# Attention and ternary feed-forward on eight cores: q's first weight halves loaded by ScalarE, fewer warm-up matmuls, new orders of work

## The chip, the cores and the metric

The kernel runs on the eight cores of one Trainium2 chip, each core with its own quarter of the query rows of one of two batches; no core waits for another. The metric is the device time of the slowest core in microseconds. A core has TensorE (matmuls), VectorE, ScalarE, GpSimd and SyncE, each with a list of instructions of its own that it works off in order; they wait for each other by semaphores.

## The reference

```python
def layernorm(x):                       # the first one has no gamma and beta
    return (x - mean) / sqrt(var + 1e-5)

x = x + attention(layernorm(x))         # x: 2 x 1024 x 256, 16 heads of 128
#   q, k, v = x W_Q, x W_K, x W_V ; causal softmax(q k / sqrt(128)) v ; out = sum over heads of z W_O
x = x + layernorm(layernorm(x), gamma, beta) @ ternary(W).T + bias
#   ternary(W) = clip(round(W / (mean|W| + 1e-5)), -1, 1)
```

Everything is in 32-bit floats.

## The kernel before

A core computes 256 query rows against the 1,024 rows of its batch. Rows come in pairs of 128-row tiles: `x0` to `x3` are the four pairs of the batch, `x4` is the pair of the core's own rows. The heads go in four groups of four (G is 0 to 3 below). k and v are never formed: for each head the queries are projected twice, first by W_Q (`("q", pair, G)`, into `qT`), then by W_K (`("qk", k, G)`, into `qk`), and the scores are these times the normalised rows themselves (`("s", g, G)`, eight tiles of 32 query rows by 4 heads, each with as many key columns as the causal mask leaves it). The probabilities times the normalised rows give `u`, then `z` by W_V and `o` by W_O.

To keep 32-bit accuracy with fast matmuls, every operand is split into a high part (ScalarE: a copy into the shorter type) and a low part (what is left: VectorE for what comes out of TensorE, GpSimd for weights and for the rows `xn`), and each product is three matmuls: high by high, low by high, high by low. So a weight that has landed goes through ScalarE (`high_weights`, L925) and GpSimd (`low_weights`, L567), and a tile in the PSUM ring of four banks through ScalarE (L979) and VectorE (L1065, L1067: `take`).

The order of everything is written out in tables, one for each engine: `TENSOR`, `SCALAR`, `VECTOR`, `GPSIMD` and `SYNC`. `("warm", n)` in `TENSOR` is n matmuls of 128 columns on an identity matrix, whose results nothing reads. `("x", p)` is the transpose of a row pair (TensorE, L664), then its split (ScalarE, VectorE). `("stat", p)` is the mean and variance of a pair (VectorE, L1033 and L1037, after its landing), `("std", p)` the inverse deviation (two small activations of ScalarE, L931 and L937), `("rstd", p)` the shift (VectorE, L1043), `("rows", p)` the normalised rows: VectorE (L1049) for x4 and the first other pair, GpSimd (L586) for the other three. `("mask",)` (VectorE, L994) makes the one block of the causal mask that differs between cores from the `positions` input, 128 rows of 129 floats (64.5 KB); the first `("max", ...)`, the row maximum of a score tile, waits for it.

Loads come out of one array, `stream`, in which each load has a block in the order of issue; `blocks(D)` lays it out from the tables. All loads are issued by SyncE: x4, x1, the two halves of q for group 0 (256 KB each), a half of k, x0, x2, the other half of k, x3, the positions, then v, o (512 KB each) and the later groups. A half of q is two runs of 1 KB in each partition of `wq_raw`; the other halves and the x pairs are one run of 2 KB.

At the start ScalarE loads its table (L951), waits for two constants and makes one small activation (L956); then comes its table of work.

Of the kernel before, what the change touches and what calls it, by code (L numbers as in the profile page):

```python
# [53 lines left out]
)  # L54
SCALAR = (
# [8 lines left out]
    ("u", 1, 1, 0), ("exp", 4, 1), ("qk", 0, 2), ("exp", 7, 1), ("hip", 0, 1, 1), ("hip", 0, 0, 1), ("u", 1, 0, 0),
    ("qk", 2, 2), ("qk", 3, 2), ("qk", 1, 2), ("zhi", 1, 0), ("high", "k", 3), ("q", 1, 3), ("exp", 2, 2),
    ("zhi", 0, 0), ("q", 0, 3), ("hip", 1, 2, 1), ("exp", 1, 2), ("high", "v", 1), ("hip", 1, 0, 1),
    ("hip", 1, 3, 1), ("exp", 4, 2), ("exp", 5, 2), ("hip", 1, 1, 1), ("u", 0, 0, 1), ("high", "o", 1),
    ("exp", 0, 2), ("exp", 6, 2), ("exp", 3, 2), ("u", 0, 1, 1), ("exp", 7, 2), ("u", 1, 0, 1), ("qk", 3, 3),
# [7 lines left out]
)  # L76
VECTOR = (
    ("stat", 4), ("stat", 1), ("rows", 4), ("rows", 1), ("x", 4), ("x", 1), ("stat", 0), ("stat", 2), ("rstd", 0),
    ("q", 1, 0), ("q", 0, 0), ("rstd", 2), ("stat", 3), ("qk", 3, 0), ("qk", 2, 0), ("rstd", 3), ("x", 0),
    ("qk", 0, 0), ("qk", 1, 0), ("x", 2), ("mask",), ("max", 1, 0), ("x", 3), ("max", 5, 0), ("flip", 5, 0),  # L80
    ("max", 7, 0), ("max", 6, 0), ("flip", 7, 0), ("max", 0, 0), ("q", 0, 1), ("flip", 6, 0), ("max", 3, 0),
    ("q", 1, 1), ("max", 4, 0), ("t", 0, 0), ("max", 2, 0), ("flip", 4, 0), ("t", 2, 0), ("qk", 0, 1), ("inv", 0),
    ("qk", 1, 1), ("qk", 2, 1), ("qk", 3, 1), ("q", 0, 2), ("q", 1, 2), ("t", 1, 0), ("max", 3, 1), ("max", 2, 1),
    ("flip", 3, 1), ("flip", 2, 1), ("max", 0, 1), ("flip", 0, 1), ("u", 0, 0, 0), ("max", 1, 1), ("u", 0, 1, 0),
    ("flip", 1, 1), ("max", 5, 1), ("wabs",), ("max", 6, 1), ("flip", 5, 1), ("flip", 6, 1), ("u", 1, 1, 0),
    ("max", 4, 1), ("flip", 4, 1), ("max", 7, 1), ("qk", 0, 2), ("flip", 7, 1), ("inv", 1), ("u", 1, 0, 0),
    ("qk", 2, 2), ("qk", 3, 2), ("z", 1, 0), ("qk", 1, 2), ("zlo", 1, 0), ("q", 1, 3), ("max", 2, 2), ("z", 0, 0),
    ("flip", 2, 2), ("zlo", 0, 0), ("max", 1, 2), ("q", 0, 3), ("flip", 1, 2), ("max", 4, 2), ("max", 5, 2),
    ("o", 0), ("flip", 4, 2), ("flip", 5, 2), ("max", 0, 2), ("u", 0, 0, 1), ("flip", 0, 2), ("max", 6, 2),
    ("max", 3, 2), ("flip", 6, 2), ("flip", 3, 2), ("u", 0, 1, 1), ("max", 7, 2), ("flip", 7, 2), ("inv", 2),  # L90
    ("u", 1, 0, 1), ("qk", 3, 3), ("u", 1, 1, 1), ("qk", 0, 3), ("z", 0, 1), ("qk", 1, 3), ("qk", 2, 3), ("z", 1, 1),
    ("max", 1, 3), ("flip", 1, 3), ("max", 3, 3), ("max", 2, 3), ("u", 0, 1, 2), ("flip", 3, 3), ("flip", 2, 3),
    ("wsum",), ("max", 0, 3), ("u", 0, 0, 2), ("flip", 0, 3), ("max", 5, 3), ("max", 4, 3), ("flip", 5, 3),
# [5 lines left out]
)  # L99
GPSIMD = (  # L100
    ("clear", 1), ("low", "q", 0, 1), ("low", "q", 0, 0), ("low", "k", 0, 1), ("xnh", 1), ("rows", 0),
    ("low", "k", 0, 0), ("rows", 2), ("rows", 3), ("xn", 1), ("xnh", 2), ("xn", 2), ("xnh", 0), ("low", "q", 1),
    ("low", "k", 1), ("xn", 0), ("split", "v", 0), ("low", "q", 2), ("xnh", 3), ("xn", 3), ("low", "o", 0),
    ("low", "k", 2), ("clear", 0), ("low", "q", 3), ("lop", 1, 1, 0), ("lop", 1, 2, 0), ("lop", 1, 3, 0),
    ("lop", 1, 0, 0), ("beta",), ("lop", 0, 1, 1), ("lop", 0, 0, 1), ("low", "k", 3), ("lop", 1, 2, 1),
    ("low", "v", 1), ("lop", 1, 0, 1), ("lop", 1, 1, 1), ("lop", 1, 3, 1), ("low", "o", 1), ("lop", 0, 0, 2),
    ("lop", 0, 1, 2), ("zlo", 0, 1), ("low", "v", 2), ("lop", 1, 2, 2), ("lop", 1, 0, 2), ("lop", 1, 1, 2),
    ("lop", 1, 3, 2), ("zlo", 1, 1), ("tern",), ("lop", 0, 0, 3), ("lop", 0, 1, 3), ("low", "o", 2),
    ("lop", 1, 1, 3), ("zlo", 0, 2), ("lop", 1, 0, 3), ("low", "v", 3), ("low", "o", 3), ("zlo", 1, 2),
    ("zlo", 0, 3), ("bias", 1), ("bias", 0),  # L110
# [1098 lines left out]
```

## Time and profile before

| | us |
|---|---|
| median of 3 runs | 176.37 (176.0 to 177.13) |
| the profiled execution's own time | 176.0 |
| its span, slowest core (core 5) | 174.1 |
| TensorE busy in the span | 167.0 (96%) |
| VectorE, ScalarE, GpSimd busy | 103.5, 98.8, 115.1 |

The span goes from the first to the last instruction of the slowest core; the run's time has 1.9 us more around it. TensorE's share is that of a pipelined engine whose matmuls overlap, so 96% says that it hardly ever stands idle, not that it runs at its peak. PE in the rows below is TensorE's matmuls, PEld its weight loads, DVE VectorE, ACT ScalarE, POOL GpSimd and SPq the DMA issues of SyncE.

### The profile page before, as it was taken

The numbers are of one execution on the slowest core, as the hardware profiler recorded it, in microseconds if no ns is written. First come the engines' busy times: TensorE is split into PE (matmuls) and PEld (weight loads), VectorE is DVE, ScalarE is ACT, GpSimd is POOL, SyncE is SP. The second block draws the span as 40 slices with busy tenths as digits, with TensorE's granted clock in tenths as the row PEclk, the third lists the DMA queues.
The fourth block names the chain that finished last, engine by engine and source line by source line (L and its number), as shares of the span: only waits on it lengthen the run. The fifth ranks groups of instructions, "written<-read, shape, count | busy, mean of one in ns | idle before, by whom it ended". The sixth has DMA issues, their size and how long they took to land.

```text
span 174.1 us, 3101 instructions; the slowest of 8 cores (173.2 to 174.1 us)
## 1 busy us (share of the span) xinstructions
PE 167.0 (96%) x1110; PEld 153.8 (88%) x1110; DVE 103.5 (59%) x219; ACT 98.8 (57%) x182; POOL 115.1 (66%) x80
## 2 busy tenths in 40 slices
PE   5997999999999999999999999999999999999982
PEld 5996879999998988999988889999988999889971
DVE  2579976896667474876567543746711465312584
ACT  3388776698884147669645244787433459411231
POOL 5269999999998005557995023999996458960230
PEclk9999999999999999999999999999999999999999
DMA  6997306279926970798402643996343334300001
GB/s 136 286 277 233 112 2 188 80 239 209 228 46 190 305 187 4 169 211 210 128 9 64 171 106 83 211 211 216 113 108 76 72 77 137 120 0 0 0 4 60
DMA packets 13071, 22.97 MB, mean 132 GB/s; under 512 B 5632, under 2 KB 6656, under 8 KB 13056
## 3 DMA queue, kind: packets, MB, share of 16 engines
q1 hardware_dynamic: 13056, 22.77, 48.9%
q8 instruction: 9, 0.15, 0.4%
q14 instruction: 6, 0.05, 0.1%
HBM read 12.26 MB, written 0.28 MB: 72 GB/s over the span
## 4 chain that ended last, share of the span: by engine, by line
PE 88%; DVE 8%; ACT 1%; issue 1%; POOL 0%; DVEq 0%; POOLq 0%
PE ring L670 53%; PE scores L670 28%; PE scores L886 4%; PE ring L745 2%; DVE qk L1065 1%; DVE stats L1033 1%; DVE xT L1065 1%; DVE qT L1067 1%; DVE mask L994 1%; DVE own_norm L1105 1%; DVE acc L1098 1%; PE ring L875 1%; DVE shift L1043 1%; DVE mv L1037 0%; ACT ownT L979 0%
## 5 line engine op out<-in xcount | busy, mean ns | idle before, releaser
L560 POOL TENSOR_TENSOR pT<-pT 128x1024 fp32r<-128x1024 f32 (+1 forms) x20 | 46.6, 2352 | 29.8 <-ACT pT L919 29.8
L670 PE MATMUL scores<-xT,qk 128*128 128x512 f32 (+3 forms) x288 | 55.2, 344 | 0.2 <-ACT turn L911 0.2
L670 PE MATMUL ring<-pT,xn 128*128 128x512 f32 (+3 forms) x288 | 54.3, 344 | 0.0
L670 PEld LDWEIGHTS ring<-pT,xn 128*128 128x128 f32 x288 | 47.7, 188 | 6.4
L670 PEld LDWEIGHTS scores<-xT,qk 128*128 128x128 f32 x288 | 46.2, 189 | 5.3 <-issue 0.3
L1004 DVE CUSTOM_DVE_ANT_0 scores<-scores,mask 128x256 f32<-128x256 f32 (+7 forms) x32 | 24.4, 764 | 15.8 <-PE scores L670 15.1
L911 ACT ACTIVATE turn<-scores,negmax 128x256 f32<-128x256 f32 (+7 forms) x30 | 21.5, 719 | 19.6 <-DVE negmax L1004 19.3
L1065 DVE TENSOR_TENSOR uT<-ring,uT 128x512 fp32r<-128x512 f32 x16 | 11.0, 688 | 25.9 <-ACT uT L979 25.9
L1017 DVE STREAM_TRANSPOSE turn<-turn 128x768 f32<-128x768 f32 (+7 forms) x26 | 20.0, 780 | 7.4 <-ACT turn L911 7.2
L979 ACT ACTIVATE uT<-ring 128x512 fp32r<-128x512 f32 x16 | 9.5, 595 | 24.2 <-PE ring L670 24.1
L919 ACT ACTIVATE pT<-pT 128x1024 fp32r<-128x1024 f32 (+1 forms) x20 | 20.4, 1032 | 0.5 <-DMA pT<-turn 0.5
L670 PE MATMUL ring<-qT,wk_s 128*128 128x256 f32 x96 | 13.8, 288 | 1.1 <-DVE qT L1067 1.1
L670 PEld LDWEIGHTS ring<-qT,wk_s 128*128 128x128 f32 x96 | 12.3, 190 | 1.6 <-DVE qT L1067 1.3
L567 POOL TENSOR_TENSOR wq_s<-wq_raw,wq_s 128x1024 fp32r<-128x1024 f32 (+1 forms) x5 | 9.8, 1961 | 5.5 <-ACT wq_s L925 5.3
L670 PE MATMUL ring<-ownT,wq_s 128*128 128x256 f32 x96 | 12.6, 284 | 0.0
L670 PE MATMUL ring<-uT,wv_s 128*128 128x256 f32 x96 | 12.6, 284 | 0.0
L979 ACT ACTIVATE qk<-ring 128x512 fp32r<-128x512 f32 x16 | 9.5, 600 | 5.3 <-PE ring L670 4.8
L670 PEld LDWEIGHTS ring<-ownT,wq_s 128*128 128x128 f32 x96 | 12.0, 191 | 0.1
L670 PEld LDWEIGHTS ring<-uT,wv_s 128*128 128x128 f32 x96 | 12.0, 192 | 0.0
L567 POOL TENSOR_TENSOR wk_s<-wk_raw,wk_s 128x1024 fp32r<-128x1024 f32 (+1 forms) x5 | 9.8, 1965 | 2.9 <-ACT wk_s L925 2.8
L1065 DVE TENSOR_TENSOR qk<-ring,qk 128x512 fp32r<-128x512 f32 x16 | 10.6, 684 | 1.6 <-ACT qk L979 1.3
L886 PE MATMUL scores<-ident_b 128*128 128x128 bf16 x83 | 7.5, 273 | 1.9 <-POOL ident_b L543 1.9
(111 smaller groups left out, 195.3 us busy)
## 6 DMA issues: line engine op xcount, KB each, us to landing
pT<-turn SPq DMA_DIRECT2D x48, 128.0 KB, 2.3
...
keys_raw<-in_stream SPq DMA_DIRECT2D x4, 256.0 KB, 5.2
```

The costliest lines, as they stand in the source:

```text
L560: pool.tensor_tensor(chunk(half, LO, c, G), f32(chunk(half, LO, c, G)), f32(chunk(half, HI, c, G)), ALU.subtract).then_inc(plo_ready, 1)
L567: pool.tensor_tensor(lo, raw, f32(hi), ALU.subtract).then_inc(w_ready[which] if pair is None else w_half[which][pair], 1)
L670: mm = pe.matmul(dst, stationary(a), moving(m), start=(first and i == 0), stop=(last and i == len(kinds) - 1), skip_group_check=True)
L745: mm = pe.transpose(dst[:, at * P:(at + 1) * P], tile, ident[:, :])
L875: mm = pe.matmul(dst[:, at:at + D], affine_r[:, a, x, kd:kd + 1].broadcast_to([P, P]), wf_s[:, kd, :], start=(at == 0 and i == 0), stop=(i ...
L886: pe.matmul(scores[:, 1, BANK:BANK + P], ident_b[:, :], ident_b[:, :], start=True, stop=True)
L911: act.activation(where, columns, ACT.Exp, bias=negmax[:, n % 2:n % 2 + 1], scale=-1.0, accum_out=rowsum[:, G, g:g + 1]).then_inc(probs_rea ...
L919: act.activation(chunk(half, HI, c, G), f32(chunk(half, LO, c, G)), ACT.Copy).then_inc(phi_ready, 1)
L979: ins = act.activation(hi, src, ACT.Copy, scale=1.0 if scale is None else scale)
L1004: dve.tensor_tensor_reduce(out=tile, in0=tile, in1=mask[:, S - granule_end(g):S], scale=-1.0, scalar=FAR, op0=ALU.add, op1=ALU.min, accum_ ...
L1017: dve.transpose(turned_probs(g), turned_probs(g)).then_inc(flip_ready, 1)
L1065: ins = dve.tensor_tensor(lo, src, f32(hi), ALU.subtract)
```

## The change

- ScalarE issues the two loads of q's halves for group 0, ahead of everything in its table of work and so behind its table load and its first activation. SyncE no longer does.
- These two halves lie in `wq_raw` one after the other (`raw_part`), so that each is one run of 2 KB in each partition; the splits read them there.
- 40 warm-up matmuls in front instead of 70, and the group of 6 behind x2 is gone.
- SyncE loads x4, the positions, x0, x2, a half of k, x1, the other half of k, x3, v, o.
- All five tables are ordered anew. x0 takes the place of x1 as the first pair of the batch, normalised by VectorE; pair 0 of q's heads comes before pair 1; v's first weights are split by ScalarE and GpSimd and o's by GpSimd alone, where it was the other way round. At the end the two tiles of output rows change places.

The core of the diff (of the tables, the first lines and SyncE's):

```diff
 TENSOR = (
-    ("warm", 70), ("x", 4), ("warm", 7, 1), ("x", 1), ("q", 1, 0), ("q", 0, 0), ("qk", 3, 0), ("qk", 2, 0), ("x", 0),
-    ("qk", 0, 0), ("qk", 1, 0), ("x", 2), ("warm", 6, 2), ("x", 3), ("s", 1, 0), ("s", 5, 0), ("s", 7, 0),
+    ("warm", 40), ("x", 4), ("warm", 7, 1), ("x", 0), ("q", 0, 0), ("q", 1, 0), ("qk", 0, 0), ("qk", 1, 0),
+    ("qk", 2, 0), ("qk", 3, 0), ("x", 2), ("x", 1), ("x", 3), ("s", 1, 0), ("s", 5, 0), ("s", 7, 0), ("s", 6, 0),
...
 SYNC = (
-    ("x", 4), ("x", 1), ("load", "q", 0, 1), ("load", "q", 0, 0), ("load", "k", 0, 1), ("x", 0), ("x", 2),
-    ("load", "k", 0, 0), ("x", 3), ("pos",), ("load", "v", 0), ("load", "o", 0), ("load", "q", 1), ("load", "k", 1),
+    ("x", 4), ("pos",), ("x", 0), ("x", 2), ("load", "k", 0, 0), ("x", 1),
+    ("load", "k", 0, 1), ("x", 3), ("load", "v", 0), ("load", "o", 0), ("load", "q", 1), ("load", "k", 1),
...
-    for item in SYNC:
+    for item in (*SYNC[:2], *SCALAR[:2], *SYNC[2:]):
...
-            raw = weight_part(RAW[which], which, pair)
+            raw = raw_part(which, pair)
...
+        def raw_part(which, pair):
+
+            if which == "q" and pair is not None:
+                return wq_raw[:, pair, :].rearrange("p (k c) -> p k c", k=KD)
+            return weight_part(RAW[which], which, pair)
```

What the new tables do on the engines that wait or are waited for at the front. Names are the program's: `acc` holds the rows of x4, `own_norm` the same normalised, `keys_raw` the rows of x0 to x3, `mv` means and variances.

VectorE, the start of the program up to the first normalised rows, before:

```order
L1033 BN_STATS stats<-acc 128x6 x2
L1037 BN_AGGR mv<-stats 128x2 x2
L1033 BN_STATS stats<-keys_raw 128x6 x2
L1037 BN_AGGR mv<-stats 128x2 x2
L1049 TENSOR_SCALAR own_norm<-acc,mv,rstd 128x256 x2
L1049 TENSOR_SCALAR keys_raw<-keys_raw,mv,rstd 128x256 x2
```

And now, from the same instruction on:

```order
L1042 BN_STATS stats<-acc 128x6 x2
L1046 BN_AGGR mv<-stats 128x2 x2
L1002 TENSOR_SCALAR mask<-positions 128x128
L1042 BN_STATS stats<-keys_raw 128x6 x2
L1046 BN_AGGR mv<-stats 128x2 x2
L1058 TENSOR_SCALAR own_norm<-acc,mv,rstd 128x256 x2
L1058 TENSOR_SCALAR keys_raw<-keys_raw,mv,rstd 128x256 x2
```

The mask has moved from behind the x tiles to the second place; the statistics in front of `own_norm` are those of x0 instead of x1.

VectorE, right behind these rows, up to the low halves of qT, before:

```order
L1065 TENSOR_TENSOR ownT<-ring,ownT 128x512
L1065 TENSOR_TENSOR xT<-ring,xT 128x2x256
L1033 BN_STATS stats<-keys_raw 128x6 x2
L1037 BN_AGGR mv<-stats 128x2 x2
L1033 BN_STATS stats<-keys_raw 128x6 x2
L1037 BN_AGGR mv<-stats 128x2 x2
L1043 SCALAR_TENSOR_TENSOR shift<-mv,rstd 128x2
L1067 SCALAR_TENSOR_TENSOR qT<-ring,qT 128x512 x2
```

And now:

```order
L1042 BN_STATS stats<-keys_raw 128x6 x2
L1046 BN_AGGR mv<-stats 128x2 x2
L1074 TENSOR_TENSOR ownT<-ring,ownT 128x512
L1074 TENSOR_TENSOR xT<-ring,xT 128x2x256
L1042 BN_STATS stats<-keys_raw 128x6 x2
L1046 BN_AGGR mv<-stats 128x2 x2
L1052 SCALAR_TENSOR_TENSOR shift<-mv,rstd 128x2
L1076 SCALAR_TENSOR_TENSOR qT<-ring,qT 128x512
L1042 BN_STATS stats<-keys_raw 128x6 x2
L1046 BN_AGGR mv<-stats 128x2 x2
L1052 SCALAR_TENSOR_TENSOR shift<-mv,rstd 128x2
L1076 SCALAR_TENSOR_TENSOR qT<-ring,qT 128x512
```

Two pairs' statistics stood between `xT` and the first qT, and the second qT followed at once. Now the statistics of x2 stand ahead of `ownT`, those of x1 ahead of the first qT, and those of x3 between the two qT.

ScalarE, from its table load to the splits of the first qk, before:

```order
L951 ACT_TABLE_LOAD
L956 ACTIVATE consts<-consts 128x1
L931 ACTIVATE rstd<-mv,consts 128x2
L937 ACTIVATE rstd<-rstd,consts 128x2
L931 ACTIVATE rstd<-mv,consts 128x2
L937 ACTIVATE rstd<-rstd,consts 128x2
L925 ACTIVATE wq_s<-wq_raw 128x2x256
L979 ACTIVATE ownT<-ring 128x512
L925 ACTIVATE wq_s<-wq_raw 128x2x256
L979 ACTIVATE xT<-ring 128x2x256
L925 ACTIVATE wk_s<-wk_raw 128x512
```

And now, from the same instruction on:

```order
L959 ACT_TABLE_LOAD
L964 ACTIVATE consts<-consts 128x1
L349 DMA wq_raw<-in_stream 128x512 x2
L939 ACTIVATE rstd<-mv,consts 128x2
L945 ACTIVATE rstd<-rstd,consts 128x2
L939 ACTIVATE rstd<-mv,consts 128x2
L945 ACTIVATE rstd<-rstd,consts 128x2
L933 ACTIVATE wq_s<-wq_raw 128x2x256
L987 ACTIVATE ownT<-ring 128x512
L933 ACTIVATE wq_s<-wq_raw 128x2x256
L987 ACTIVATE xT<-ring 128x2x256
L933 ACTIVATE wk_s<-wk_raw 128x512
```

Only the two loads have come in here; they stand behind the first activation. What the rows read has changed: the second pair of `rstd` is x0's, and the weights are those of q's pair 0 first.

## Rows read from the trace of the kernel before

**Rows 1.** The chain that ended last, in order of time: start us, us, what.

```profile
1.87 6.48 PE scores L886 x70
...
13.59 1.20 DVE qT L1067 x2
...
19.62 1.06 DVE mask L994
...
22.09 5.43 PE scores L670 x24
...
166.79 1.45 PE ring L670 x12
```

**Rows 2.** Waits of TensorE: us in total, times, longest.

```profile
PE ring L670 <- DVE qT L1067: 1.1, 1, 1.1
...
PE scores L670 <- ACT turn L911: 0.2, 1, 0.2
```

**Rows 3.** Windows: stretch, us, busy of PE, PEld, DVE, ACT, POOL, then clock, DMA.

```profile
30.00:40.00 10.00, 10.00 (x75) 9.70 (x74) 8.78 (x20) 8.27 (x19) 9.84 (x6) 1.00 0.58 167
```

**Rows 4.** Order of time, 0 to 22 us: start, us, engine, line, operation [idle before].

```profile
0.72 0.39 SPq L479 DMA_DIRECT2D acc<-in_stream  x1
...
1.17 0.42 SPq L482 DMA_DIRECT2D keys_raw<-in_stream  x1
...
1.63 1.31 SPq L348 DMA_DIRECT2D wq_raw<-in_stream  x2
...
2.01 0.29 ACT L956 ACTIVATE consts<-consts 128x1 f32<-128x1 f32 x1
...
3.43 0.75 DVE L1033 BATCH_NORM_STATS2 stats<-acc 128x6 f32<-128x256 f32 x2 [2.40 <-DMA acc<-in_stream]
...
4.22 0.25 DVE L1037 BATCH_NORM_AGGREGATE mv<-stats 128x2 f32<-128x6 f32 x2
...
5.37 0.71 DVE L1049 TENSOR_SCALAR own_norm<-acc,mv,rstd 128x256 f32<-128x256 f32 x2
...
8.18 0.61 PE L664 MATMUL ring<-ident,own_norm 128*128 128x128 f32 x4
...
9.48 3.15 PE L670 MATMUL ring<-ownT,wq_s 128*128 128x256 f32 x24
...
18.86 3.07 PE L670 MATMUL scores<-xT,qk 128*128 128x256 f32 x18
```

**Rows 5.** Order of time near 19.5 us: VectorE's mask, GpSimd beside it.

```profile
19.53 1.05 POOL L576 TENSOR_TENSOR xn<-keys_raw,consts 128x512 fp32r<-128x512 f32 x1
19.54 1.13 DVE L994 TENSOR_SCALAR mask<-positions 128x128 bf16<-128x128 f32 x1
```

**Rows 6.** Windows of the warm-up line L886 alone, 4 to 6 us: core 0, core 5.

```profile
4.00:6.00 2.00, 2.00 (x31) 2.00 (x30) 1.00 0.89 170
...
4.00:6.00 2.00, 2.00 (x21) 2.00 (x20) 1.00 0.70 181
```

**Rows 7.** First DMA issues, core 5: KB, us from issue to landing.

```profile
acc<-in_stream SPq DMA_DIRECT2D x1, 256.0 KB, 2.7
...
keys_raw<-in_stream SPq DMA_DIRECT2D x1, 256.0 KB, 3.2
...
wq_raw<-in_stream SPq DMA_DIRECT2D x1, 256.0 KB, 4.2
```

**Rows 8.** ScalarE by line and shape, 6 to 24 us: busy us, mean ns.

```profile
L979 ACT ACTIVATE qk<-ring 128x512 fp32r<-128x512 f32 x4 | 2.4, 596 | 0.6 <-PE ring L670 0.5
...
L937 ACT ACTIVATE rstd<-rstd,consts 128x2 f32<-128x2 f32 x4 | 1.2, 296 | 0.1
```

**Rows 9.** GpSimd's normalisation of rows, 2 to 24 us, same columns.

```profile
L586 POOL TENSOR_SCALAR keys_raw<-keys_raw,rstd,shift 128x256 f32<-128x256 f32 x6 | 3.3, 556 | 0.2
```

**Rows 10.** The third DMA issue, core 4: KB, us from issue to landing.

```profile
wq_raw<-in_stream SPq DMA_DIRECT2D x1, 256.0 KB, 5.6
```

**Rows 11.** Cores: span and clock.

```profile
core 4: 173.9 us, clock 0.996
core 5: 174.1 us, clock 1.000
```

More of the change, by code:

```diff
@@ L64 @@
[L64 to L68, printed above, removed]
@@ L76 @@
+    ("zhi", 0, 3), ("zhi", 1, 3), ("xf", 0), ("std", 5), ("xf", 1), ("std", 6),
 )
 VECTOR = (
[L78 to L91, printed above, removed]
@@ L92 @@
-    ("max", 1, 3), ("flip", 1, 3), ("max", 3, 3), ("max", 2, 3), ("u", 0, 1, 2), ("flip", 3, 3), ("flip", 2, 3),
-    ("wsum",), ("max", 0, 3), ("u", 0, 0, 2), ("flip", 0, 3), ("max", 5, 3), ("max", 4, 3), ("flip", 5, 3),
[5 rows of a table removed]
+    ("stat", 4), ("mask",), ("stat", 0), ("rows", 4), ("rows", 0), ("stat", 2), ("x", 4), ("x", 0), ("stat", 1),
+    ("rstd", 2), ("q", 0, 0), ("stat", 3), ("rstd", 1), ("q", 1, 0), ("qk", 0, 0), ("rstd", 3), ("qk", 1, 0),
+    ("qk", 2, 0), ("qk", 3, 0), ("x", 2), ("x", 1), ("max", 1, 0), ("x", 3), ("max", 5, 0), ("flip", 5, 0),
@@ L99 @@
+    ("inv", 2), ("u", 1, 0, 1), ("qk", 1, 3), ("qk", 0, 3), ("qk", 3, 3), ("qk", 2, 3), ("o", 0), ("max", 1, 3),
+    ("z", 1, 1), ("flip", 1, 3), ("max", 3, 3), ("z", 0, 1), ("flip", 3, 3), ("max", 2, 3), ("max", 0, 3),
+    ("zlo", 0, 1), ("flip", 2, 3), ("flip", 0, 3), ("u", 0, 0, 2), ("max", 5, 3), ("u", 0, 1, 2), ("flip", 5, 3),
+    ("u", 1, 0, 2), ("max", 4, 3), ("flip", 4, 3), ("u", 1, 1, 2), ("wsum",), ("max", 7, 3), ("max", 6, 3),
[4 rows of a table added]
 )
 GPSIMD = (
-    ("clear", 1), ("low", "q", 0, 1), ("low", "q", 0, 0), ("low", "k", 0, 1), ("xnh", 1), ("rows", 0),
@@ L102 @@
[L102 to L110, printed above, removed]
+    ("clear", 1), ("low", "q", 0, 0), ("low", "q", 0, 1), ("low", "k", 0, 0), ("rows", 2), ("low", "k", 0, 1),
+    ("rows", 1), ("rows", 3), ("xnh", 0), ("xnh", 1), ("xn", 0), ("xn", 1), ("low", "q", 1), ("low", "k", 1),
@@ new lines @@
+    ("xnh", 2), ("xn", 2), ("xnh", 3), ("xn", 3), ("low", "q", 2), ("low", "v", 0), ("split", "o", 0),
+    ("low", "k", 2), ("clear", 0), ("low", "q", 3), ("lop", 1, 1, 0), ("lop", 1, 0, 0), ("lop", 1, 2, 0),
+    ("lop", 1, 3, 0), ("beta",), ("lop", 0, 0, 1), ("lop", 0, 1, 1), ("low", "k", 3), ("low", "v", 1),
+    ("lop", 1, 0, 1), ("lop", 1, 2, 1), ("lop", 1, 3, 1), ("lop", 1, 1, 1), ("zlo", 0, 0), ("lop", 0, 1, 2),
+    ("lop", 0, 0, 2), ("low", "o", 1), ("lop", 1, 3, 2), ("lop", 1, 0, 2), ("lop", 1, 1, 2), ("lop", 1, 2, 2),
@@ L111 @@
+    ("zlo", 1, 1), ("low", "v", 2), ("lop", 0, 0, 3), ("lop", 0, 1, 3), ("tern",), ("low", "o", 2), ("lop", 1, 1, 3),
+    ("zlo", 1, 2), ("lop", 1, 0, 3), ("zlo", 0, 2), ("low", "o", 3), ("low", "v", 3), ("zlo", 0, 3), ("bias", 0),
+    ("bias", 1),
 )
 SYNC = (
-    ("x", 4), ("x", 1), ("load", "q", 0, 1), ("load", "q", 0, 0), ("load", "k", 0, 1), ("x", 0), ("x", 2),
-    ("load", "k", 0, 0), ("x", 3), ("pos",), ("load", "v", 0), ("load", "o", 0), ("load", "q", 1), ("load", "k", 1),
-    ("load", "q", 2), ("load", "k", 2), ("load", "v", 1), ("load", "q", 3), ("wave", 1, 1, 0), ("wave", 1, 2, 0),
@@ L121 @@
-    ("wave", 0, 1, 3), ("wave", 0, 0, 3), ("wave", 0, 3, 3), ("wave", 0, 2, 3), ("wave", 1, 2, 3), ("wave", 1, 3, 3),
-    ("wave", 1, 1, 3), ("wave", 1, 0, 3), ("load", "o", 3), ("invout", 3), ("invin", 3), ("out", 1), ("out", 0),
+    ("x", 4), ("pos",), ("x", 0), ("x", 2), ("load", "k", 0, 0), ("x", 1),
+    ("load", "k", 0, 1), ("x", 3), ("load", "v", 0), ("load", "o", 0), ("load", "q", 1), ("load", "k", 1),
+    ("load", "q", 2), ("load", "k", 2), ("small",), ("load", "q", 3), ("wave", 1, 1, 0), ("wave", 1, 0, 0),
@@ L123 @@
+    ("wave", 0, 0, 3), ("wave", 0, 1, 3), ("wave", 0, 3, 3), ("load", "v", 3), ("wave", 1, 1, 3), ("wave", 1, 2, 3),
+    ("wave", 1, 3, 3), ("wave", 1, 0, 3), ("invout", 3), ("load", "o", 3), ("invin", 3), ("out", 0), ("out", 1),
 )
@@ L563, in low_weights @@
             def low_weights(which, G, pair=None):
-                raw, hi, lo = (weight_part(ap, which, pair) for ap in (RAW[which], parts_of(which, G)[:, HI], parts_of(which, G)[:, LO]))
+                raw = raw_part(which, pair)
+                hi, lo = (weight_part(parts_of(which, G)[:, part], which, pair) for part in (HI, LO))
                 pool.wait_ge(w_hi, weight_no[(which, G) if pair is None else (which, G, pair)])
@@ L923, in high_weights @@
                 wait_weights(act, which, G, pair)
-                raw, hi = (weight_part(ap, which, pair) for ap in (RAW[which], parts_of(which, G)[:, HI]))
+                raw, hi = raw_part(which, pair), weight_part(parts_of(which, G)[:, HI], which, pair)
                 act.activation(hi, raw, ACT.Copy).then_inc(w_hi, 1)
@@ L1019, in low_weights @@
             def low_weights(which, G, pair=None):
-                raw, hi, lo = (weight_part(ap, which, pair) for ap in (RAW[which], parts_of(which, G)[:, HI], parts_of(which, G)[:, LO]))
+                raw = raw_part(which, pair)
+                hi, lo = (weight_part(parts_of(which, G)[:, part], which, pair) for part in (HI, LO))
                 dve.wait_ge(w_hi, weight_no[(which, G) if pair is None else (which, G, pair)])
```

45 lines of the change are left out of this document (31 added, 14 removed), and 43 rows, old and new, of tables (SCALAR, TENSOR, VECTOR).

## The prediction

> **What bounds the kernel now.** I read the chain of waits first, then TensorE's own waits, then the first 22 us in order of time, then the landings. In the chain, 70 small warm-up matmuls fill TensorE from 1.87 us, the front of the program follows, and from 22.09 us every step up to the last projection that ends at 168.24 us is TensorE [rows 1]. TensorE's waits hold only two small entries after its first matmul that belong to the front: 1.1 us for VectorE's half of qT and 0.2 us for an exponential [rows 2]. A middle stretch shows 10.00 us busy of 10.00 [rows 3]. So the middle gives nothing back by reordering; the change keeps its matmuls (only warm-ups go: 30 of the first row, and 6 later) and can only add waits there. The time is decided by when TensorE gets from the start to its unbroken run, plus the end.
>
> The front of the profiled core has three limits in a row. The first tile (the block's own rows, "x4") is normalised by 6.08 us (5.37 + 0.71), but its transpose starts at 8.18, since the 70 warm-ups stand before it [rows 4, 1]. Then qT's low half stands behind two statistics and a shift on VectorE [rows 1, 2]. Then the mask stands before the first row maximum, 1.13 us [rows 5].
>
> **The change part by part.** All times are for the profiled core (176.0 us, of which 174.1 is the span and 1.9 lies around it; the median of the three runs is 176.37, 0.37 above it). I apply the sum to the median.
>
> *Start of x4.* Forty warm-ups instead of 70 end near 6.1 us (21 in 2 us, so about 0.1 us each, from 1.87 [rows 6]). So the warm-ups no longer hold x4; what is late next is VectorE, where the own rows' normalisation now stands behind the mask and behind the statistics of x0, and so behind x0's landing. Landings: the own rows at 0.72 + 2.7 = 3.4, the second 256 KB at 1.17 + 3.2 = 4.4, the third (a q half) at 1.63 + 4.2 = 5.8 [rows 4, 7]. A 256 KB transfer thus costs 1.0 to 1.4 in its turn. The positions (64.5 KB) now go second. A quarter of the cheaper price is 0.25; small pieces might cost them as much as a whole tile, 1.4: I take 0.3, by their size, and keep the rest in the range. x0 then lands at 3.4 + 0.3 + 1.0 = 4.7 if nothing shares the engines with it, and at up to 3.4 + 0.3 + 1.0 + 1.4 = 6.1 if q's first half shares them evenly. That half is issued by ScalarE after its first activation (2.01 to 2.30), 0.7 later than SyncE's 1.63 and 0.6 after x0's new issue near 1.7; no row shows how two queues share. I take the middle, 5.4. Mask: it needs the positions (near 4.0) and VectorE (free at 4.47), and costs up to the 1.13 of the row [rows 5], most of it before x0 lands; with the whole 1.13 the statistics start at 5.6, 0.2 late, with less they start on time, and that is what I take, GpSimd being idle then. Statistics 0.75 + 0.25, own rows 0.71 [rows 4]: 7.1, and x4 starts near 7.2. Gain 8.2 - 7.2 = 1.0.
>
> In the trace the mask ran from 19.54 to 20.67, and GpSimd's xn, which began 0.01 before it, ended at 20.58 [rows 5]. The Trainium skill (SBUF — State Buffer, "Who interferes with whom") says that some VectorE modes and a GpSimd operation take one pair of ports in turn, whole instruction by whole instruction; the trace agrees as far as these two rows go: the mask ended 0.09 after that operation. By that rule the mask costs the front nothing; by the row's whole length the sum would be 1.0 instead of 1.2.
>
> *From x4 to the first score tile.* Before: 8.18 to 18.86 (its first score matmul), 10.7 us [rows 4]. After, ScalarE's row of work is the chain: x4's transpose and split take 1.25 (transpose with its hand-over 0.65, split 0.60), then stand q's second half, x0, k's first half, the deviation of tile 2, q00, k's second half, q10, the deviation of tile 1, qk00, qk10, the deviation of tile 3. That is 8 at 0.60 and 3 at 2 x 0.296, 6.6 us [rows 8]; then a shift, two normalisations on GpSimd (2 x 0.556 [rows 9]) and x3's transpose, 1.8 in all. Sum 1.25 + 6.6 + 1.8 = 9.65, so the first score matmul is at 7.2 + 9.65 = 16.85. Gain 10.7 - 9.65 = 1.05, call it 1.0: it is the 1.1 us wait for qT that goes, since only one statistic now stands ahead of each qT on VectorE; what is late next is tile 3's normalisation. Bounds: nothing (another wait takes its place), and 2.0 if the four halves, issued as one run per partition, land early and ScalarE never waits.
>
> *From the first score tile to the run.* 0.2 us of the wait for the exponential goes with the mask; the second tile now waits for VectorE's x1 instead, whose split stands behind the four qk splits. I take 0.2 gain, bounds -0.3 and 0.2.
>
> *Middle and end.* GpSimd is the engine to fear in the middle (9.84 of 10.00 us in the stretch shown [rows 3]): its list up to the first probability splits holds the same work, and on TensorE two more score tiles and a qk job now stand before the weighted rows that need the last of them, so an earlier TensorE meets no later GpSimd. The end is the same list with the two row tiles exchanged. Both at 0; bounds 0 and +1.0 for the middle, as any of the moved jobs can meet a late partner and the run has no slack to hide it.
>
> *The slowest core.* The sum so far is 2.2 for this core. But all eight count. On core 4 the third transfer landed 5.6 after its issue, not 4.2 [rows 7, 10]: 1.4 later. Before, the warm-ups covered most of that for x4 (core 4's span is no longer than core 5's [rows 11]); now x4 hangs on a landing in that place. I subtract 1.0 of that, as x0 has x4 and the small positions ahead of it where that transfer had two whole tiles. Bounds 0 and 1.9.
>
> Sum: 1.0 + 1.0 + 0.2 - 1.0 = 1.2 us. 176.4 - 1.2 = 175.2.
>
> **Rivals.**
>
> *A: the landings are kind on every core.* x0 lands before 5 us everywhere and the halves, one piece per partition, come no later than before. For it: the second transfer landed at 4.4 on this core. Against it: core 4's third at 7.2. The 1.0 for the slowest core is not paid, and x4 may gain up to 0.7 more: 176.4 - 2.2 = 174.2, down to 173.5.
>
> *B: the loads only change places.* q's halves on a second queue take x0's turns, and are themselves later than before, since they wait for the activation that ends at 2.30. On core 4 x0 would land at about 7.2; with 1.7 for the statistics and the own rows x4 starts near 9.0, and the first score matmul near 18.7, where it is now. 176.4. For it: the halves are issued later than now. Against it: SyncE asks for x0 0.6 before ScalarE can ask for the first half. All loads are issued by SyncE so far, so no row decides it. The Trainium skill (DMA: Bandwidth & Descriptors, "Queues, rings and completion order") says that each DMA engine goes round between the queues that have work for it; by that rule x0 and the first q half finish together, at the 6.1 above on this core, and the sum would be 0.5 instead of 1.2.
>
> *C, the slower side: TensorE falls back to 1.2 GHz.* The first warm-ups run at the lower level: 21 in a stretch of 2 us on core 5, where core 0, already at 2.4 GHz in part of it, has 31 [rows 6]; cores rise at different moments. With 40 warm-ups TensorE is idle from about 6.1 (5.5 on a core that rose early) until x4 at 7.2 or later, and then works in pieces. If the clock does not rise, or falls again, the 24 q matmuls (3.15 us as a group before, a short wait included [rows 4]) cost about 2.9 more, of which ScalarE's chain hides about 1.0; with the 24 qk matmuls it is twice that. One such core is enough: +1.9 to +3.9 against the 1.2: 177.1 to 179, about 178.3. [...] Against it: the 1.1 us of idling for qT [rows 2] left TensorE at full speed behind it (24 matmuls in 5.43 us, most of them 512 columns wide, from 22.09 [rows 1]).
>
> **How the numbers follow.** Chances: forecast 0.36, A 0.25, B 0.22, C 0.17. 1% of 176.37 is 1.8 us, about what a measurement of this kernel can tell from no change. A lies beyond it (0.25), and of the forecast's own spread (0.3 to 2.4 gained) about a third (0.12): faster 0.37. Of C about 0.14 lies above 178.1: slower 0.14. The rest, 0.49, is within 1%. The range reaches from A's 173.6 to the near end of C, 177.2; the forecast alone would be 174.0 to 176.1.
>
> **What would show it.** Right: x4's transpose near 7.2 and not at the end of the warm-ups, TensorE's 1.1 us wait for qT gone, the first score matmul near 17 on a quick core and 18 on the slowest, and no new wait of TensorE after it. The step on x4 is wrong if the transpose comes before 6.7 or after 8.2; the landing term, if x0 lands more than 0.7 us from 5.4 on this core or the slowest core is not the one with late landings; C shows as a granted clock under 1.00, or q matmuls at twice their spacing, between 6 and 14 us. The forecast as a whole is wrong if the unbroken run starts earlier but the end does not follow: then a wait in the middle took it.

## The result, and the profile after

The changed kernel takes 178.13 us (median of 7 runs, 177.53 at the least), the kernel before 176.01 in the same comparison (7 runs); the ratio is 1.0098 [1.0078, 1.0118], 1.7 us slower. Runs in which the cores of a die were disturbed at a lower clock are left out of every ratio here; of these seven it is one, of 196.79 us, and the median of the other six is 177.91. The forecast was 175.2 with a range to 177.2: wrong in sign, and outside the range.

The chain that ended last, of the slowest core (core 2), in order of time (start us, us, what), from two stretches of it:

```profile
1.64 6.46 DMA keys_raw<-in_stream
...
9.83 1.12 PE ring L672 x4
...
12.55 3.86 PE ring L678 x24
...
18.39 1.22 PE ring L678 x8
...
21.19 2.82 PE scores L678 x18
...
168.47 1.45 PE ring L678 x12
```

It answers to [rows 1]. The chain no longer starts with warm-ups: it starts with the landing of x0. The wait of TensorE that has come in (total us, times, longest), where [rows 2] had 1.1 for qT:

```profile
PE ring L672 <- DVE own_norm L1058: 3.5, 1, 3.5
```

The same core in order of time (start, us, engine, line, operation [idle before]), to be held against [rows 4]:

```profile
1.97 0.41 ACTq L349 DMA_DIRECT2D wq_raw<-in_stream  x1
...
4.83 0.25 DVE L1002 TENSOR_SCALAR mask<-positions 128x128 bf16<-128x128 f32 x1
...
8.12 0.75 DVE L1042 BATCH_NORM_STATS2 stats<-keys_raw 128x6 f32<-128x256 f32 x2 [3.04 <-DMA keys_raw<-in_stream]
...
9.83 1.12 PE L672 MATMUL ring<-ident,own_norm 128*128 128x128 f32 x4 [3.51 <-DVE own_norm L1058]
...
12.20 4.20 PE L678 MATMUL ring<-ownT,wq_s 128*128 128x256 f32 x24
...
20.95 3.30 PE L678 MATMUL scores<-xT,qk 128*128 128x256 f32 x19
```

So between the two slowest cores: x4's transpose 1.65 later (9.83 against 8.18); from there to the first score matmul 11.12 us against 10.68, 0.44 more; from it to the end of the last projection 148.97 (168.47 + 1.45 - 20.95) against 149.38, 0.41 less; from there to the end of the span 5.68 against 5.86. That is the 1.5 us by which the span grew (175.6 against 174.1). This execution has 2.5 us around its span, where the one before had 1.9 and other runs of the changed kernel 1.9 to 2.1, so the 1.7 of the ratio is the fair figure, and not the 2.1 between 178.13 and 176.01.

The first DMA issues of this core (KB, us from issue to landing), to be held against [rows 7]; ScalarE's first half is from a slightly longer stretch of the same core:

```profile
acc<-in_stream SPq DMA_DIRECT2D x1, 256.0 KB, 3.1
keys_raw<-in_stream SPq DMA_DIRECT2D x1, 256.0 KB, 6.5
positions<-in_positions SPq DMA_DIRECT2D x1, 64.5 KB, 3.3
...
wq_raw<-in_stream ACTq DMA_DIRECT2D x1, 256.0 KB, 6.5
```

x0 landed at 1.64 + 6.46 = 8.10, and between 7.5 and 8.2 on every core; the second transfer before had landed at 4.4 [rows 4, 7]. q's first half was issued 0.33 behind x0 and landed at 8.43, 0.33 behind it. The Trainium skill (DMA: Bandwidth & Descriptors, "Queues, rings and completion order") has each DMA engine go round between the queues that have work for it, which the prediction set beside rival B. Six cores agree, on which the two ended 0.2 to 0.3 us apart; on cores 0 and 4 x0 came 1.1 and 1.4 us ahead.

TensorE's clock, first on core 1 (windows: stretch, us, busy of PE, PEld, DVE, ACT, POOL, then granted clock, DMA share, GB/s):

```profile
8.00:10.00 2.00, 0.60 (x3) 0.60 (x4) 1.89 (x8) 1.11 (x3) 0.01 (x1) 0.56 0.93 313
...
12.00:14.00 2.00, 2.00 (x11) 2.00 (x11) 1.22 (x3) 1.59 (x4) 1.67 (x2) 0.50 1.02 299
...
16.00:18.00 2.00, 2.00 (x19) 2.00 (x18) 1.42 (x7) 1.58 (x5) 1.42 (x2) 1.00 0.18 74
```

and on core 2:

```profile
12.00:14.00 2.00, 2.00 (x11) 2.00 (x10) 1.09 (x3) 1.48 (x5) 1.50 (x2) 1.00 0.99 321
...
30.00:40.00 10.00, 10.00 (x75) 9.69 (x75) 8.76 (x19) 8.00 (x18) 9.53 (x7) 1.00 0.48 149
```

On core 1 TensorE had gone up to 2.4 GHz during the warm-ups (at 4.85 us), stood idle from their end until x4, was granted half (1.2 GHz) around 8.3 us, and did the q matmuls at that level: 11 in 2 us, where 19 go at the full clock. Cores 0, 4, 6 and 7 fell likewise, at 7.9 to 9.7 us, and all five rose again at 12.6 to 15.1. On core 2 the column says 1.00 in the same stretch, but it holds the same 11 matmuls: there the count is to be read, and not the column, whose first change on this core is a rise at 14.7. Cores 3 and 5 are like it: on these three the 40 warm-ups, which end at 6.3, had not brought the clock up at all. The middle is as full as it was: 10.00 busy of 10.00, as in [rows 3].

### The profile page after: what moved, and what is told of

Read it like the earlier page. It is cut to its first block, busy times and chain, and to the rows that moved or that the text cites. A ratio compares the mean times of both kernels' runs of the same rounds, so it can differ in the third digit from the quotient of the medians.

```text
span 175.4 us, 3029 instructions; the slowest of 8 cores (174.6 to 175.6 us)
## 1 busy us (share of the span) xinstructions
PE 166.2 (95%) x1074; PEld 153.1 (87%) x1074; DVE 103.8 (59%) x219; ACT 99.3 (57%) x182; POOL 115.5 (66%) x80
## 4 chain that ended last, share of the span: by engine, by line
PE 90%; DMA 4%; DVE 3%; ACT 1%; issue 0%; SPq 0%; DVEq 0%
PE ring L678 56%; PE scores L678 30%; DMA keys_raw<-in_stream 4%; PE ring L672 2%; PE ring L753 2%; DVE stats L1042 1%; ACT qk L987 1%; DVE own_norm L1114 1%; DVE acc L1107 1%; PE ring L883 1%; PE scores L894 0%; DVE own_norm L1058 0%; ACT qT L987 0%; DVE ownT L1076 0%; SPq L491 0%
## 5 line engine op out<-in xcount | busy, mean ns | idle before, releaser
L919 ACT ACTIVATE turn<-scores,negmax 128x256 f32<-128x256 f32 (+7 forms) x30 | 21.6, 720 | 18.9 <-DVE negmax L1012 18.7
L1074 DVE TENSOR_TENSOR uT<-ring,uT 128x512 fp32r<-128x512 f32 x16 | 11.1, 691 | 25.3 <-ACT uT L987 25.2
L678 PE MATMUL ring<-ownT,wq_s 128*128 128x256 f32 x96 | 13.4, 296 | 0.0
L678 PE MATMUL ring<-qT,wk_s 128*128 128x256 f32 x96 | 12.8, 286 | 0.1
L678 PEld LDWEIGHTS ring<-ownT,wq_s 128*128 128x128 f32 x96 | 12.8, 203 | 0.0
L575 POOL TENSOR_TENSOR wv_s<-wv_raw,wv_s 128x1024 fp32r<-128x1024 f32 x4 | 9.8, 2447 | 3.2 <-ACT wv_s L933 3.2
L1074 DVE TENSOR_TENSOR qk<-ring,qk 128x512 fp32r<-128x512 f32 x16 | 10.8, 687 | 1.0 <-ACT qk L987 0.7
L575 POOL TENSOR_TENSOR wo_s<-wo_raw,wo_s 128x1024 fp32r<-128x1024 f32 x2 | 4.8, 2409 | 10.0 <-ACT wo_s L933 10.0
```

What stands on the lines that cost most here:

```text
L575: pool.tensor_tensor(lo, raw, f32(hi), ALU.subtract).then_inc(w_ready[which] if pair is None else w_half[which][pair], 1)
L678: mm = pe.matmul(dst, stationary(a), moving(m), start=(first and i == 0), stop=(last and i == len(kinds) - 1), skip_group_check=True)
L919: act.activation(where, columns, ACT.Exp, bias=negmax[:, n % 2:n % 2 + 1], scale=-1.0, accum_out=rowsum[:, G, g:g + 1]).then_inc(probs_rea ...
L1074: ins = dve.tensor_tensor(lo, src, f32(hi), ALU.subtract)
```

## The experiments

Ratios to the kernel before, each from the comparison on its own chip:

| kernel | ratio [95%] |
|---|---|
| the change | 1.0098 [1.0078, 1.0118] |
| e1: it with 96 warm-ups | 1.0042 [1.0021, 1.0064] |
| e2: it with the own rows first on VectorE and ScalarE | 1.014 [1.0094, 1.0186] |
| e3: it with q's halves by SyncE | 1.005 [1.0015, 1.0085] |
| e4: before with 40 warm-ups | 1.013 [1.0009, 1.0251] |
| e5: e3 with 76 warm-ups | 0.998 [0.9947, 1.0013] |
| e6: the change with the landings of before | 1.0012 [0.9999, 1.0025] |
| e7: before with q's halves by ScalarE | 1.0115 [1.0088, 1.0141] |
| e8: before with contiguous halves | 0.9998 [0.9981, 1.0015] |
| e9: the change with the positions late | 1.0102 [1.004, 1.0164] |
| e10: e5 with the positions late | 1.0015 [0.9988, 1.0041] |
| e11: e5 with 90 warm-ups | 0.9969 [0.9947, 0.9991] |
| e12: e10 with the mask early | 1.0003 [0.9976, 1.0031] |

**e1, 96 warm-ups.** What is the clock worth?

```diff
-    ("warm", 40), ("x", 4), ("warm", 7, 1), ("x", 0),
+    ("warm", 96), ("x", 4), ("warm", 7, 1), ("x", 0),
```

> The changed kernel with 96 warm-up matmuls in front instead of 40, nothing else. Theory of the clock: TensorE then stays at 2.4 GHz from the warm-ups to x4, the 24 q matmuls take near 3.1 us instead of 4.2 on the slowest core of the changed kernel, the first score matmul comes about 1 us earlier, and the time falls from 178.1 to about 177.1. Theory of the landing: TensorE is not the chain at the front, x4 still starts near 9.8 us behind x0's landing, and the time stays within 0.3 of 178.1.

No core fell: each rose once, between 5.5 and 7.9 us, and stayed. TensorE of the slowest core:

```profile
1.87 8.39 PE L894 MATMUL scores<-ident_b 128*128 128x128 bf16 x96 [1.87 <-POOL ident_b L550]
10.10 0.61 PE L672 MATMUL ring<-ident,own_norm 128*128 128x128 f32 x4
...
20.46 1.74 PE L678 MATMUL scores<-xT,qk 128*128 128x256 f32 x10
```

x4 starts no earlier than with 40 warm-ups, and still the kernel is 0.56% faster than the change: 1.0 us, the price of the low clock. From x4 to the first score matmul it takes 10.36 on this core, and 9.86 on core 3. The 0.42% that are left, 0.7 us, are there with the clock up: x0 landed at 7.1 to 8.0 on six cores and at 4.6 and 4.8 on two, and q's second half at 9.1 to 11.7. It is not the loads alone that hold x4 there: on seven of the eight cores it starts as the 96 warm-ups end, on the two with the early x0 4.6 and 5.3 us after the landing. So 1.0 is what the clock is worth with x4 as late as in the change, and 0.7 what that lateness costs.

**e2, the own rows first.** Is x4 the delay, as it stands behind x0's statistics?

```diff
 SCALAR
-    ("std", 4), ("std", 0), ("high", "q", 0, 0), ("x", 4), ("high", "q", 0, 1), ("x", 0), ("high", "k", 0, 0),
+    ("std", 4), ("x", 4), ("std", 0), ("high", "q", 0, 0), ("high", "q", 0, 1), ("x", 0), ("high", "k", 0, 0),
 VECTOR
-    ("stat", 4), ("mask",), ("stat", 0), ("rows", 4), ("rows", 0), ("stat", 2), ("x", 4), ("x", 0), ("stat", 1),
+    ("stat", 4), ("mask",), ("rows", 4), ("x", 4), ("stat", 0), ("rows", 0), ("stat", 2), ("x", 0), ("stat", 1),
```

> The changed kernel with the own rows' normalisation (and the split of x4 on VectorE and ScalarE) moved ahead of x0's statistics, so that x4 no longer waits for x0's landing. Theory of the landing: x4's transpose starts at 6.2 to 6.6 us instead of 9.8, the q matmuls start at about 9.3 instead of 12.2, behind the landing of q's first half (8.4), and the first score matmul comes 1.0 to 1.5 us earlier: about 176.8. Rival: the weights' splits are the chain and x4 was not; then the first score matmul and the time stay within 0.3 of 178.1.

x4 went to 6.1 to 6.7 us and the kernel got no faster (the two intervals overlap). ScalarE of the slowest core shows why:

```profile
6.91 0.60 ACT L987 ACTIVATE ownT<-ring 128x512 fp32r<-128x512 f32 x1 [1.62 <-PE ring L672]
9.21 0.30 ACT L939 ACTIVATE rstd<-mv,consts 128x2 f32<-128x2 f32 x1 [1.70 <-DVE mv L1046]
...
9.74 1.35 ACT L933 ACTIVATE wq_s<-wq_raw 128x512 fp32r<-128x512 f32 x2
```

The split of the weights stands behind x0's deviation, and so behind x0's landing and its statistics; q's matmuls start at 11.4 on this core (12.2 in the change), after 3.4 us of idling that now lies behind x4, and the clock falls all the same. That x4 alone was the delay is refuted. That the loads hold all the rest is not shown: on this core x0 landed at 7.0, but its statistics stood behind ownT's low half on VectorE until 8.15, and the weights, which landed at 8.5, waited until 9.74; this kernel's own order took that time.

**e3, q's halves by SyncE.**

```diff
-    ("x", 4), ("pos",), ("x", 0), ("x", 2), ("load", "k", 0, 0), ("x", 1),
+    ("x", 4), ("pos",), ("x", 0), ("load", "q", 0, 0), ("load", "q", 0, 1), ("x", 2), ("load", "k", 0, 0), ("x", 1),
```

> The changed kernel with q's two halves issued by SyncE again, behind x4, the positions and x0, still as one run per partition. Theory that the two queues share the DMA engines: x0 lands at 5.0 to 6.0 us on most cores instead of 7.5 to 8.2, q's first half at 6.5 to 7.5, x4 starts at 7.0 to 8.0, and the time falls by 1 to 2 us to about 176.5. Rival, that DMA stands nearly still between 4 and 5.5 us whatever is in its queues: x0 lands after 6.5 us on most cores, and the time falls by less than 0.5.

The first issues of the slowest core:

```profile
keys_raw<-in_stream SPq DMA_DIRECT2D x1, 256.0 KB, 4.7
```

x0 lands at 6.35 to 6.9, 1.3 us earlier on the mean of the cores, and x4 starts at 8.1 to 8.7. By the ratios about half of the loss is gone; the clock still falls on seven cores, and on the eighth it rises only at 14.3.

**e4, the kernel before with 40 warm-ups.**

```diff
-    ("warm", 70), ("x", 4), ("warm", 7, 1), ("x", 1),
+    ("warm", 40), ("x", 4), ("warm", 7, 1), ("x", 1),
```

> The kernel before with 40 warm-up matmuls instead of 70, nothing else. By the prediction's step, x4 starts at 6.2 to 6.6 us instead of 8.2 and the time falls by up to 1 us, since the rest of the front moves with it. Theory of the clock: TensorE works in pieces until the weights are there, the granted clock falls or does not rise on some cores, and the time is the same or up to 1.5 us slower than before (176.0 to 177.5). Theory that the weights' landings bound the front past x4: no change within 0.3.

Unclear: the ratio rests on three runs, 176.69, 178.39 and 179.23 us, an interval of 2.4%. In the profiled run x4 starts at 6.1 to 6.6 on every core. In the three runs most cores took 172.0 to 174.1, where 173.2 to 174.1 stood before, but one or two in each took 174.9 to 177.1, at a granted clock of 0.97 to 0.99 in the two longer runs. So fewer warm-ups gain up to a microsecond on most cores, and the time is that of the core that is late.

**e5, e3 with 76 warm-ups.**

> The changed kernel with q's halves issued by SyncE behind x0 (as in e3) and 76 warm-ups. Theory that the loss is two separate things, x0's late landing by sharing and the lower clock: x4 starts at 8.1 to 8.9 us, q's matmuls take 2.9 to 3.3 us on every core, the first score matmul comes at 17.8 to 18.6, and the time is 175.3 to 176.0, below the kernel before or level with it. Rival, that something else in the new orders costs 1 us or more: 176.8 or more.

0.7% below e3, 1.2 us, about the clock's price in e1. Seven of ten runs took 175.3 to 175.8; in two, of 176.97 and 177.41, one core ended at 175.2 and 175.5 with a clock of 0.985, and in a third, of 178.26, which the ratio does not count, two cores at 175.5 and 176.4 with 0.983 and 0.985. The first of these was profiled, its core 1 (windows):

```profile
10.00:12.00 2.00, 0.95 (x7) 0.68 (x6) 1.14 (x5) 1.06 (x3) 1.43 (x2) 1.00 0.97 250
...
14.00:16.00 2.00, 2.00 (x11) 2.00 (x10) 1.62 (x6) 0.59 (x2) 1.86 (x3) 0.50 1.00 328
```

On that core x2 landed at 10.8 instead of 8.4 to 10.2. In the new order of VectorE the statistics of x2 stand ahead of ownT's low half, so TensorE waited 1.5 us for it and then fell.

**e6, the landings of before under the change's order.** Loads x4, x0, q, q, k, x2, k, x1, x3, positions by SyncE; statistics one place later, the mask before the first row maximum, 70 warm-ups.

> The changed kernel with q's halves by SyncE, x0 as the second transfer and the positions behind x3, the mask in front of the first row maximum again, x2's statistics behind the takes of x4 and x0 on VectorE, and 70 warm-ups: the landings of the kernel before with the rest of the new orders. Theory that the positions push x0 into the stretch in which DMA nearly stands: x0 lands at 4.4 to 5.2 us on every core, x4 starts at 7.2 to 8.2 (the end of the warm-ups), the first score matmul at 17.3 to 18.3, and the time is 175.0 to 175.6, the best so far. Rival, that the front past x4 is bound by the weights' landings: x4 as said, but the first score matmul stays at 18.2 to 18.9, and the time is 175.6 to 176.1 (the 0.45 us that the later part of the new orders saves is all).

x0 lands at 4.3 to 5.2 and the clock holds, yet the first score matmul comes at 18.8 to 19.75, where it came at 18.2 to 18.9 before, so neither expectation was met. The waits moved behind x4:

```profile
PE ring L677 <- POOL wk_s L574: 1.1, 1, 1.1
PE ring L671 <- POOL keys_raw L593: 0.9, 1, 0.9
```

GpSimd's split of k and its rows of x3 came late there, behind statistics that my own order had put one place later; this kernel says nothing more on the change.

**e7 and e8, parts of the change on the kernel before.** e7 has ScalarE issue q's halves, contiguous, and nothing else; e8 has the contiguous halves alone.

```diff
 SCALAR (e7)
+    ("load", "q", 0, 1), ("load", "q", 0, 0),
 SYNC (e7)
-    ("x", 4), ("x", 1), ("load", "q", 0, 1), ("load", "q", 0, 0), ("load", "k", 0, 1), ("x", 0), ("x", 2),
+    ("x", 4), ("x", 1), ("load", "k", 0, 1), ("x", 0), ("x", 2),
```

> The kernel before with one part of the change alone: q's halves contiguous and issued by ScalarE behind its first activation; 70 warm-ups and the old orders. Theory of sharing: x1 lands at 5.0 to 8.0 us instead of 4.4 to 5.2 and the first q half 1 to 2 us later than before; the own rows, behind x1's statistics, are late, x4 starts at 8.5 to 9.7, and the time rises by 1.0 to 2.0 us to about 177.5. Rival, that x1 goes through before q's packets arrive: x1 lands below 5.3, x4 still starts at the end of the warm-ups, and the time stays within 0.4 of before.

> The kernel before with q's halves contiguous in the partition (one run of 2 KB instead of two of 1 KB) and nothing else. Theory that DMA's slow stretch from 4 to 5.5 us is in time and not in the size of the pieces: q's halves land within 0.5 us of before and the time stays within 0.3. Rival, that the 1 KB pieces cause it: q's first half lands about 1 us earlier on most cores, and the time falls by 0.3 to 1.0.

The issues of e7's slowest core, both halves, and TensorE's wait there:

```profile
wq_raw<-in_stream ACTq DMA_DIRECT2D x2, 256.0 KB, 7.8
```

```profile
PE ring L678 <- ACT ownT L987: 1.8, 1, 1.8
```

and of e8's:

```profile
wq_raw<-in_stream SPq DMA_DIRECT2D x2, 256.0 KB, 5.8
```

One run per partition does nothing (e8). Issuing by ScalarE alone costs as much as the whole change: x1 still lands at 4.1 to 4.9 on seven cores, so it does not lose its turn, but the halves land at 8.35 to 9.2 and 9.9 to 11.1, where they had landed at 5.7 to 7.6 and 6.9 to 8.7. In SyncE's queue they stood ahead of k and the x pairs; on a queue of their own they share with them. TensorE waits for ownT's high half, which stands behind a half's split on ScalarE. Neither expectation was met. On cores 1 (the slowest) and 4 the clock fell as well, at 11.7 us; the six others took 1.5 us more than before on their mean without it.

**e9, the positions behind x3**, and the mask before the first row maximum; ScalarE's loads and 40 warm-ups stay.

```diff
-    ("x", 4), ("pos",), ("x", 0), ("x", 2), ("load", "k", 0, 0), ("x", 1),
-    ("load", "k", 0, 1), ("x", 3), ("load", "v", 0),
+    ("x", 4), ("x", 0), ("x", 2), ("load", "k", 0, 0), ("x", 1),
+    ("load", "k", 0, 1), ("x", 3), ("pos",), ("load", "v", 0),
```

> The changed kernel with the positions behind x3 and the mask in front of the first row maximum, as in the kernel before; ScalarE still issues q's halves, 40 warm-ups. Theory that x0 is late because the positions push it into the time in which q's packets and the slow stretch begin: x0 lands at 4.1 to 5.2 us on most cores, as x1 did in e7, x4 starts at 6.4 to 7.2 instead of 9.2 to 10.0; q's first half still lands at 8 to 9.2, TensorE waits for it between x4 and the q matmuls, and the time falls only to 176.8 to 177.8. Rival, that the sharing alone makes x0 late: x0 lands at 6.5 or later on most cores and the time stays within 0.4 of 178.1.

The first issues of the slowest core (core 4), from two stretches, and its TensorE waits:

```profile
keys_raw<-in_stream SPq DMA_DIRECT2D x1, 256.0 KB, 3.0
...
wq_raw<-in_stream ACTq DMA_DIRECT2D x2, 256.0 KB, 7.9
```

```profile
PE ring L678 <- ACT ownT L987: 2.2, 1, 2.2
...
PE scores L678 <- ACT turn L919: 1.1, 1, 1.1
```

x0 lands at 4.1 to 5.0 on every core: 64.5 KB of positions ahead of it had cost it 3.3 us on the mean, though q's halves are as late as ever. x4 starts at 6.0 to 6.8, and the time is the same: TensorE now waits 2.2 us for what stands behind the halves, and 1.1 us for an exponential behind the mask. On cores 0 and 4 the clock falls, at 11.4 and 11.7 us. The mask itself, on core 0 and on core 4:

```profile
20.62 0.28 DVE L1002 TENSOR_SCALAR mask<-positions 128x128 bf16<-128x128 f32 x1
...
21.24 1.45 DVE L1002 TENSOR_SCALAR mask<-positions 128x128 bf16<-128x128 f32 x1
```

From the first score matmul to TensorE's last instruction it took 151.8 us on core 0 with the short mask, and 153.0 to 153.1 on the seven cores with the long one (by the same measure 152.1 before and 151.7 in the change): 1.2 us for an instruction that can take 0.25.

**e10, e5 with the positions behind x3** and the mask before the first maximum.

> e5 with the positions behind x3 and the mask in front of the first row maximum; x2's statistics stay ahead of the take of x4, as in the changed kernel; 76 warm-ups. Theory that x0's landing sets x4: x0 lands at 4.3 to 5.2 us, x4 starts at 7.3 to 8.3 (the end of the warm-ups) instead of 7.9 to 8.7, the first score matmul comes at 17.4 to 18.2, and the time is 175.0 to 175.5. Rival, that the chain past x4 is bound by other work (as in e6, where x4 was early and the first score matmul late): first score matmul at 18.0 or later and the time 175.5 to 176.3.

x0 at 4.2 to 4.8, first score matmul at 17.6 to 18.7, the earliest of the change's versions; then 153.0 us to TensorE's last instruction on every core, 1.3 more than the 151.7 of e5. The mask gives back what the positions gained.

**e11, e5 with 90 warm-ups.**

> e5 with 90 warm-ups instead of 76. Theory of the clock: the single cores that fell to 1.2 GHz in e5 (spans of 175.2 to 176.4 beside 173) no longer do, the slow ones among its runs (176.9 to 178.3) go away, and since x4 starts at 7.9 to 8.7 the warm-ups' end (8 to 9.6) costs up to 0.5: runs within 175.4 to 176.0. Rival, that the falls come from waits behind the q matmuls and not from the front: single cores of 175 and more appear as often as in e5.

The best ratio: 0.3% below the kernel before, though e5's interval overlaps. x4 is later (8.7 to 9.5), but no core falls, and in eleven runs of 175.44 to 176.19 none ends later than 174.4 or has a clock under 0.993. Three of the cores profiled:

```profile
core 5: 173.8 us, clock 1.000
core 6: 173.6 us, clock 0.996
core 7: 174.0 us, clock 1.000
```

**e12, e10 with the mask behind the statistics of x2**, the positions behind q's halves.

> The kernel of e10 (q halves by SyncE, x0 second, 76 warm-ups) with the positions behind q's halves instead of behind x3, and the mask on VectorE behind the statistics of x2, where VectorE waited 1.05 us for the transposed own rows and GpSimd had no work, instead of in front of the first row maximum. In e10 the run after the first score matmul took 153.0 us on the cores whose mask ran 1.45 us beside GpSimd, and 151.8 in e9 on the one core whose mask took 0.28. Theory (the mask costs 1.3 us in front of the first maximum and the positions cost x0 some 2 us in second place): x0 stays at 4.2 to 4.8, the mask takes 0.25 to 0.3, the wait of TensorE for the exponential (1.1 us in e10) goes, first score matmul 17.6 to 18.8 as in e10 or up to 0.3 later, from there to the end 151.7; 175.2 to 175.5. Rival (the positions cost what stands behind them wherever they are, and a mask that VectorE has to take before the transposes waits for them): x2, k and x1 land 0.5 to 1 us later, TensorE waits for k or the rows, first score matmul 18.8 to 19.8; 176.0 to 176.6.

Both were half right. From the first score matmul to TensorE's last instruction it is 151.7 again, but x2 lands 1 us later (9.4 to 10.8), and the mask behind its statistics now stands ahead of ownT. TensorE's wait and the mask of core 0, then the mask of core 1:

```profile
PE ring L677 <- DVE ownT L1073: 1.3, 1, 1.3
```

```profile
10.68 1.34 DVE L1001 TENSOR_SCALAR mask<-positions 128x128 bf16<-128x128 f32 x1
...
10.71 0.25 DVE L1001 TENSOR_SCALAR mask<-positions 128x128 bf16<-128x128 f32 x1
```

On core 0 GpSimd had begun a split 0.02 us before the mask (10.66, 1.27 us long), and the mask ended 0.09 after it; on core 1 GpSimd began 0.09 after the mask, which took 0.25. In [rows 5] it was 0.01 and 0.09. On cores 3, 5 and 6 the mask met the last 0.3 us of a split and took 0.35 to 0.39.

## Why the prediction was wrong

**What bounds the kernel: right.** The middle is full, and the change was decided before the first score matmul.

**Start of x4: the failed step.** It had x0 landing at 5.4, between 4.7 and 6.1, and x4 near 7.2. x0 landed at 8.10 and x4 started at 9.83; from the landing on the step was right (1.7 us for statistics and own rows, as worked out). Two terms in it were mis-sized. The positions were priced at 0.3 by their bytes, 1.4 at most: in second place they cost x0 3.3 us beside ScalarE's loads (e9) and 2.2 without them (e3 against e10; means of the cores, here and below). Sharing with q's first half was priced at 0.7 of at most 1.4: it took 1.3 behind the positions (e3), and 0.2 without them (e9 against e10). So the positions were the larger error, and the sharing costs x0 much only where they stand ahead of it. Without either x0 lands near 4.4 (e10), with both near 7.9, where the upper end had allowed 1.7 for the two. The step also asked only when x0 lands; that q's halves come later on ScalarE's queue had no term in the sum. e9 and e7 show that with x0 or x1 early these halves become the wait (2.2 and 1.8 us of TensorE on the slowest core), and e7 cost as much as the change.

**From x4 to the first score tile.** 9.65 forecast; 9.86 to 10.36 at the full clock (e1), 11.12 in the change. The number is near, the chain was not ScalarE's alone, and that is luck. In the change TensorE's own q matmuls stand in it (3.86 us in the chain above). At the full clock (e11, core 1) it goes over ScalarE to 11.3 us, then over VectorE:

```profile
11.33 0.69 DVE xT L1073
12.02 0.67 DVE stats L1041 x2
...
15.91 0.61 DVE qT L1075
...
16.57 1.22 PE ring L677 x8
```

The step had ScalarE's row alone as the chain; VectorE's takes, with a pair's statistics and a shift ahead of each qT, are as long. TensorE's 1.1 us wait for qT did go, as the step said.

**The mask: right in kind, too small.** Beside an idle GpSimd it took 0.25 on all eight cores, and the run after the first score matmul became 0.4 us shorter, where 0.2 was taken. The Trainium skill (SBUF — State Buffer, "Who interferes with whom") says that a VectorE operation in a two-port mode and one of GpSimd contend for the shared ports, and that the one issued first holds them for its whole instruction. The rows agree as to whole instructions: the mask took 0.25 where GpSimd had nothing running as it began, 0.28 to 0.56 behind the end of an operation (e6, e9, e12) and 1.1 to 1.46 behind a whole one, and ended 0.1 after it. They do not show which of two goes first by their recorded starts: in e9 on seven cores the mask had begun 0.07 us before the operation that it then waited out, while the one before that was in its last 0.1.

**Middle and end: right.** No new wait behind the first score matmul.

**The slowest core.** 1.0 was taken off for one core with late landings. All eight were late, and their spans lie within 1.0 us in the profiled run (174.6 to 175.6) and 1.4 to 3.1 in five others.

**The rivals.** A was wrong. B was half right: q's halves are later than before (e7), but that they take x0's turns holds only behind the positions; without them x0 or x1 lands at 4.1 to 5.0 on all but one core (e7, e9). C, which stood outside the sum, happened: TensorE idled until x4, and did q at 1.2 GHz. It cost 1.0 us by e1 (about 0.5 to 1.5 by the two intervals), not the 1.9 to 3.9 given: q's group took 4.20 us on core 2, 1.05 more than [rows 4] and not 2.9 (24 matmuls at 11 in 2 us are 4.4), and the clock was back by the qk matmuls. That C's 178.3 lies beside the measured 178.13 is luck: it has 3.1 us of clock on top of a gain that did not come. By e1 the loss of 1.7 is 1.0 of clock and 0.7 of the late start.
